# A four-layer state-space tower: transposed mode tables and taps made in the front, or inside each layer

### What is the reference?

```python
def s4_block(u, log_dt, Alog, Aim, Cre, Cim, D, Wout, bout):
    Lq = u.shape[-1]
    dt = jnp.exp(log_dt)[:, None]
    A = -jnp.exp(Alog) + 1j * Aim
    C = Cre + 1j * Cim
    dtA = A * dt
    Cd = C * (jnp.exp(dtA) - 1.0) / A
    vand = jnp.exp(dtA[:, :, None] * jnp.arange(Lq))
    K = 2.0 * jnp.real(jnp.einsum('hn,hnl->hl', Cd, vand))
    n = 2 * Lq
    y = jnp.fft.irfft(jnp.fft.rfft(u, n=n) * jnp.fft.rfft(K, n=n), n=n)[..., :Lq]
    y = y + D[:, None] * u
    y = jax.nn.gelu(y)
    z = jnp.einsum('oh,bhl->bol', Wout, y) + bout[None, :, None]
    z1, z2 = jnp.split(z, 2, axis=1)
    return z1 * jax.nn.sigmoid(z2)
```

### Which lines change?

The front no longer turns the tables, makes taps or stores either; it only makes and stores `vch`. Each layer loads `vt` alone, turns it on TensorE in eight rounds of eight channels, ScalarE copies each round to `pt`, and TensorE makes the taps of a channel as a matmul with one column. The taps are copied, turned, given the skip term D, stored to DRAM (32 KB) and read back as `t0`. In the front, the convolutions and gathers of the last two sequences follow those of the first two, and VectorE makes three groups of phases and products ahead of the row arithmetic and of the coefficients' turn. The positions have their buffer to themselves from the start, and the turns are loaded elsewhere.

```diff
-            def p_store(m):
-                i, c = m // CHUNKS, m % CHUNKS
-                sp.wait_ge(s["p_out"], 2 * m + 2)
-                load(p_dram[i][:, c * HCH * P:(c + 1) * HCH * P], pch[c].rearrange("p h t -> p (h t)"), p_stored[c])
-
-            def k_store(m):
-                i, c = m // CHUNKS, m % CHUNKS
-                sp.wait_ge(s["k_out"], m + 1)
-                for q in range(4):
-                    load(dram(k_dram, (i * D + HCH * c + q) * 2 * P + P, [[4 * 2 * P, 1], [4 * 2 * P, 4], [1, P]]),
-                         kst[32 * q:32 * q + 1, c % 2], par["k_stored"][c % 2])
-
             load_bytes(2)
             load_bytes(3)
-            context(0)
-            context(1)
             for m in range(16):
                 v_store(m)
                 if m + 4 < 16:
                     turn_load(m + 4)
+                if m == 2:
+                    context(0)
+                    context(1)
                 if m == 3:
                     rate_load(2)
                 if m == 7:
                     rate_load(3)
-                if m:
-                    p_store(m - 1)
-                    k_store(m - 1)
-                if m == 9:
+                if m == 10:
                     context(2)
                     context(3)
-                if m == 13:
-                    sp.wait_ge(s["turned"], 16)
-                    load(pos[:, :, :], dram(a["fside_BS_continuous_positions"], 0, [[0, P], [L, B], [1, L]]), s["pos_in"])
-            p_store(15)
-            k_store(15)
...
                 load(vt.rearrange("p h t -> p (h t)"), v_dram[l], s["vt_in"])
+                sp.wait_ge(s["ktt_out"], l + 1)
+                load(k_dram[l][:, P:2 * P], ktt, s["k_stored"])
+                sp.wait_ge(s["k_stored"], 16 * (l + 1))
                 if l:
                     sp.wait_ge(s["y_ps"], 4 * l)
                 else:
-                    sp.wait_ge(s["f0_ps"], 16)
-                load(pt.rearrange("p h t -> p (h t)"), p_dram[l], s["pt_in"])
-                if l == 0:
                     sp.wait_ge(s["f0t_ps"], 4)
                 load(t0, dram(k_dram, l * 2 * P * D + 1, [[1, P], [2 * P, D], [1, P]]), s["t0_in"])
...
-            def modes_out(m):
-                i, c = m // CHUNKS, m % CHUNKS
-                if i:
-                    act.wait_ge(p_stored[c], 16 * i)
-                    act.wait_ge(s["chunk_used"], m - 3)
-                for g in range(2):
-                    act.wait_ge(s["v_ps"], 2 * m + g + 1)
-                    A(pch[c][:, 8 * g:8 * g + 8, :].rearrange("p h t -> p (h t)"),
-                      ps[:, 2 + 2 * g:4 + 2 * g, :].rearrange("p a b -> p (a b)"), ACT.Copy).then_inc(s["p_out"], 1)
-
             decay(0)
+            for m in range(3):
+                sines(m)
+            act.wait_ge(s["row_dve"], 3)
+            A(row[:, 16:21], row[:, 11:16], ACT.Sin, scale=TWO_PI).then_inc(s["row_act"], 1)
             for b in range(2):
                 first_gelu(b)
             for b in range(2):
@@ -613,21 +579,19 @@
             for b in range(2):
                 context_out(b)
             decay(1)
-            for m in range(16):
+            for m in range(3, 16):
                 sines(m)
-                if m and m != 8:
-                    modes_out(m - 1)
+                if m == 5:
+                    first_gelu(2)
+                    first_gelu(3)
                 if m == 7:
-                    first_gelu(2)
-                    modes_out(7)
-                    first_gelu(3)
                     second_gelu(2)
                     second_gelu(3)
                     context_out(2)
                     context_out(3)
                     decay(2)
+                if m == 9:
                     decay(3)
-            modes_out(15)
...
+            def modes_out(l):
+                for r in range(8):
+                    act.wait_ge(s["p_ps"], l * 8 + r + 1)
+                    A(pt[:, 8 * r:8 * r + 8, :].rearrange("p h t -> p (h t)"),
+                      ps[:, 4 + 2 * (r % 2):6 + 2 * (r % 2), :].rearrange("p a b -> p (a b)"), ACT.Copy)\
+                        .then_inc(s["p_out"], 1)
+                act.wait_ge(s["kt_ps"], l + 1)
+                A(kt, ps[:, 1, 0:D], ACT.Copy).then_inc(s["kt_out"], 1)
+                act.wait_ge(s["ktt_ps"], l + 1)
+                A(ktt[:, 1:P], ps[0:D, 3, 1:P], ACT.Copy)
+                A(ktt[:, 0:1], ps[0:D, 3, 0:1], ACT.Identity, bias=dcur[:, :]).then_inc(s["ktt_out"], 1)
+
+            modes_out(0)
...
                 act.wait_ge(s["ln_var"], l + 5)
                 A(lnw[:, 3], lnw[:, 2], ACT.Sqrt).then_inc(s["ln_sd"], 1)
+                if past(l):
+                    modes_out(l)
...
-            def modes(m, g):
-                c = m % CHUNKS
-                pe.wait_ge(s["v_ready"], m + 1)
-                if m:
-                    pe.wait_ge(s["p_out"], 2 * m - 1 + g)
-                elif g:
-                    pe.wait_ge(s["ctx_row"], 2)
-                for q in range(8):
-                    ins = pe.transpose(ps[:, 2 + 2 * g + q // 4, P * (q % 4):P * (q % 4) + P],
-                                       vch[c][:, 8 * g + q].rearrange("p r n -> p (r n)"), ident)
-                ins.then_inc(s["v_ps"], 1)
-
-            def taps(m):
-                i, c = m // CHUNKS, m % CHUNKS
-                pe.wait_ge(s["rt_out"], 2)
-                pe.wait_ge(s["p_out"], 2 * m + 2)
-                if m >= 2:
-                    pe.wait_ge(s["k_out"], m - 1)
-                for g in range(4):
-                    for q in range(4):
-                        h = D * i + HCH * c + 4 * g + q
-                        ins = mm(ps[32 * q:32 * q + 32, m % 2, P * g:P * g + P], cf[:, h:h + 32], pch[c][:, 4 * g + q, :])
-                ins.then_inc(s["chunk_used"], 1)
-
-            def chunk(m):
-                modes(m, 0)
-                modes(m, 1)
-                taps(m)
-
             first_conv(0)
+            gather(0)
             first_conv(1)
+            gather(1)
             second_conv(0)
-            gather(0)
             second_conv(1)
             third_conv(0)
             third_conv(1)
-            gather(1)
+            first_conv(2)
+            first_conv(3)
             pe.wait_ge(s["tin_ready"], 1)
             pe.wait_ge(s["amp_out"], 4)
+            pe.wait_ge(s["ctx_row"], 2)
             for k in range(5):
                 for q in range(2):
                     j = 2 * k + q
-                    ins = pe.transpose(ps[:, (6, 7, 0)[j // 4], P * (j % 4):P * (j % 4) + P],
+                    ins = pe.transpose(ps[:, (6, 7, 5)[j // 4], P * (j % 4):P * (j % 4) + P],
                                        tin[:, k, q].rearrange("p a n -> p (a n)"), ident)
             ins.then_inc(s["rt_ps"], 1)
-            for m in range(16):
-                if m == 7:
-                    first_conv(2)
-                chunk(m)
-                if m == 7:
-                    first_conv(3)
-                    for b in (2, 3):
-                        second_conv(b)
-                    for b in (2, 3):
-                        third_conv(b)
-                    gather(2)
-                    gather(3)
+            gather(2)
+            gather(3)
+            for b in (2, 3):
+                second_conv(b)
+            for b in (2, 3):
+                third_conv(b)
...
+            def modes(l):
+                def taps(r):
+                    pe.wait_ge(s["p_out"], l * 8 + r + 1)
+                    for h in range(8 * r, 8 * r + 8):
+                        ins = mm(ps[:, 1, h:h + 1], pt[:, h, :], cfc[:, h:h + 1])
+                    return ins
+                pe.wait_ge(s["vt_in"], l * 16 + 16)
+                if past(l):
+                    pe.wait_ge(s["sig_done"], l * 4)
+                else:
+                    pe.wait_ge(s["f0_out"], 4)
+                    pe.wait_ge(s["ht_ffn"], 4)
+                for r in range(8):
+                    if r >= 2:
+                        pe.wait_ge(s["p_out"], l * 8 + r - 1)
+                    for q in range(8):
+                        ins = pe.transpose(ps[:, 4 + 2 * (r % 2) + q // 4, P * (q % 4):P * (q % 4) + P], vt[:, 8 * r + q, :],
+                                           ident)
+                    ins.then_inc(s["p_ps"], 1)
+                    if r == 1:
+                        pe.wait_ge(s["coef_now"], l + 1)
+                        if past(l):
+                            pe.wait_ge(s["mean_ready"], l * POOL_UNITS)
+                    if r >= 2:
+                        taps(r - 2)
+                taps(6)
+                taps(7).then_inc(s["kt_ps"], 1)
+                pe.wait_ge(s["kt_out"], l + 1)
+                if past(l):
+                    pe.wait_ge(s["cen_ready"], 12 + l * (4 - POOL_UNITS))
+                pe.nop().then_inc(s["wait_taken"], 1)
+                pe.transpose(ps[0:D, 3, 0:P], kt, ident).then_inc(s["ktt_ps"], 1)
+
+            modes(0)
...
+                if past(l):
```

(154 more changed lines are left out.)

### What did one profiled run look like?

The page is one execution under the profiler, slowest core; times in us unless marked ns, Lnnn a source line. Parts: engine busy times, 40 slices in busy tenths (PEclk is TensorE's granted clock), DMA queues, the critical chain, the costliest instruction groups (busy, mean ns, idle before and its releaser), DMA issues. The chain is left out here.

```text
span 1276.8 us, 11540 instructions
## 1 busy us (share of the span) xinstructions
PE 758.7 (59%) x4423; PEld 358.2 (28%) x4423; DVE 862.3 (68%) x1185; ACT 584.7 (46%) x528; POOL 45.7 (4%) x37
## 2 busy tenths in 40 slices
PE   6756845052625252544894893443635435789998
PEld 3344335010101110112442332423433332322222
DVE  5675075999999999986446547777676776542233
ACT  3553445898889888961401120232232312312232
POOL 0000000000000000000000001012010200000000
PEclk9877867577776767676796796676767666576798
DMA  7399079200000000002003008383744301000000
GB/s 259 75 348 368 13 249 358 88 1 0 1 0 0 1 0 0 1 0 49 0 1 131 1 1 264 133 264 132 243 152 171 92 0 18 1 0 1 8 9 16
DMA packets 66469, 110.03 MB, mean 86 GB/s; under 512 B 23344, under 2 KB 57904, under 8 KB 60664
## 3 DMA queue, kind: packets, MB, share of 16 engines
q1 hardware_dynamic: 66424, 109.44, 25.5%
HBM read 74.41 MB, written 35.01 MB: 86 GB/s over the span
## 5 line engine op out<-in xcount | busy, mean ns | idle before, releaser
L830 PE MATMUL ps<-big 128*32 128x128 f32 (+11 forms) x1456 | 376.7, 540 | 75.1 <-POOL big L529 58.4
L830 PE MATMUL ps<-big,amp 128*64 128x512 f32 x512 | 147.7, 742 | 212.8 <-DVE big L1532 212.8
L830 PEld LDWEIGHTS ps<-big 128*32 128x32 f32 (+8 forms) x1456 | 142.0, 182 | 297.7 <-issue 241.9
L1532 DVE SCALAR_TENSOR_TENSOR big<-big,prm 128x1024 f32<-128x1024 f32 x128 | 154.4, 1278 | 6.1 <-ACT big L655 5.1
L655 ACT ACTIVATE big<-xq,prm 128x1024 f32<-128x1024 f32 x128 | 134.8, 1135 | 0.3
L662 ACT ACTIVATE big<-big,cst 128x8192 f32<-128x8192 f32 x16 | 113.9, 7126 | 39.1 <-DVE big L1521 39.0
L830 PEld LDWEIGHTS ps<-big,amp 128*64 128x64 f32 x512 | 43.4, 171 | 314.6 <-DVE big L1532 199.9
L1921 DVE TENSOR_TENSOR big<-big,ps 128x512 f32<-128x512 f32 x64 | 44.0, 688 | 83.9 <-ACT big L803 83.6
L803 ACT ACTIVATE big<-ps,big 128x512 f32<-128x512 f32 x64 | 44.0, 687 | 113.4 <-PE ps L830 113.4
L1518 DVE TENSOR_SCALAR big<-xd,prm 128x1024 int32<-128x1024 f32 x128 | 94.0, 808 | 0.6
L1521 DVE TENSOR_SCALAR big<-big 128x8192 int32<-128x8192 int32 x16 | 70.8, 4427 | 0.6
(11 more groups left out here) (313 smaller groups left out, 987.5 us busy)
## 6 DMA issues: line engine op xcount, KB each, us to landing
mode_tables_t<-big SPq DMA_DIRECT2D x16, 1024.0 KB, 5.2
big<-mode_tables_t SPq DMA_DIRECT2D x4, 4096.0 KB, 13.5
big<-mode_tables SPq DMA_DIRECT2D x4, 4096.0 KB, 12.5
big<-taps SPq DMA_DIRECT2D x4, 4096.0 KB, 26.2
pos<-rates_and_turns SPq DMA_DIRECT2D x16, 512.0 KB, 7.3
big<-rates_and_turns SPq DMA_DIRECT2D x4, 2048.0 KB, 12.3
mode_tables<-xd SPq DMA_DIRECT2D x8, 1024.0 KB, 9.3
mode_tables<-xq SPq DMA_DIRECT2D x8, 1024.0 KB, 13.9
```

Source lines behind the costliest of these rows:

```text
L830: return pe.matmul(out, lhsT, rhs, start=start, stop=stop)
L1532: ins = v.scalar_tensor_tensor(w, w, prm[:, b, st + j, 13 + sc:14 + sc], qb[p][:, j, sc], ALU.mult, ALU.mult)
```

### What were the times without the change?

| what | value |
|---|---|
| median of 3 runs | 1277.9 us (1274.24 to 1301.16) |
| the profiled execution's own time, its span | 1278.61 us, 1276.8 us |
| busy: TensorE, VectorE, ScalarE | 758.7, 862.3, 584.7 us |
| mean granted TensorE clock | 0.731 of full speed |
| `big<-taps`, the load of `t0`, 4,096 KB, x4 | 26.2 us from issue to landing (median) |
| `big<-mode_tables`, the load of `pt` issued just before it, 4,096 KB, x4 | 12.5 us |
| `mode_tables_t<-big`, a store of `vch`, 1,024 KB, x16 | 5.2 us |
| `pos<-rates_and_turns`, a load of 512 KB for the phases, x16 | 7.3 us |
| ScalarE's copy of a 128x1024 turned group out of PSUM (line 605) | 1.02 us in the timeline |

### Faster or slower?

The edit cost 5.4% of the run time.

The changed kernel takes 1345.47 us (median of 4 runs, 1341.28 to 1356.56) where the kernel before takes 1277.68 us: a ratio of 1.0541, with a 95% interval of 1.0495 to 1.0587. It is 68 us slower.

The account below looks back on a forecast made before the run. The prediction took two stretches to carry the change: a front loop that no engine fills, and the layers, where the work returns. From 1278 us, less 53 in the front, plus 46 in the layers, it forecast about 1270 us, range 1238 to 1300.

Parts of the forecast that it names:

- the front win 53 us: Front's 16-group loop: relieved of turning, copying, taps and stores, the field begins near 172 us, gaining 53 us, 40 to 65.
- the four layers lose 46: Rounds between square root and products: the moved work costs 18 us in the first layer, 9.5 in each other, 46 in all.
- about 88: Front: time in us until three groups are ahead and the coefficients done; then 13 groups at 6 to 7 us.
- 64 taps are 128 instructions of, by my estimate, 0.075 to 0.123 us: TensorE in each layer: the taps take 9.6 to 15.7 us, beside 7.9 us for 64 turns.
- less 1.5 us for a warmer TensorE: Each layer: a deduction from the 11 us by which its products come later, leaving 9.5 us.
- 21 us from the square root to the products: Each layer: about 21 us of rounds after ScalarE's square root, where 10 us were before, so 11 us later.
- VectorE's recurrence would hide that: Each layer: the Toeplitz load starts after the taps, but TensorE's 17.6 us wait for VectorE's recurrence should cover it.
- The way to slower that the prediction named: Layers: one-column taps at the cold pace and a 26 us Toeplitz load outlasting the recurrence, 10 us more per layer, about 1310 us.

### Why was the prediction wrong?

**The main cause.** The change turned each layer's taps into 64 float32 matmuls, each of which loads a 128x128 table as weights for a single column. These taps cost about 100 us in all: with 7/8 of them left out the kernel took 1232.67 us (0.966 of the kernel before, where the changed kernel is 1.054), and with all of them kept but the operands exchanged (32 columns of coefficients loaded, the table's 128 columns streamed) 1244.78 us (0.973). Some 60 us of it are the clock. While the taps run, TensorE is busy for 37 of 38 us and yet granted 0.50, the 1.2 GHz level; with the same loads and 128 columns streamed instead of one, the clock rose to 1.00 after the first round and the kernel took 1282.06 us (1.000), although it streams more. The other 37 us (1282.06 less 1244.78) are the form of the taps at the higher level: 0.112 us for an instruction that loads 128 columns, 0.036 us (0.57 / 16) for one that loads 32, in four column groups.

The Trainium skill, TensorE: Matmul & The Clock Gate, section "What's actually happening", says that the throttled clock is the default and that activity releases it. The trace agrees only in part: 37 us of a busy TensorE did not release it, and columns streamed behind the same loads did. The Trainium skill, TensorEngine Tiling (Array Packing), section "When to Use Tiling", advises exchanging the stationary and the streaming operand, with column tiling, where the streamed dimension is at most 64. The trace agrees: with the exchange, sixteen tap instructions took 0.57 us instead of 3.27, part of it by the clock, 1.00 instead of 0.50.

**Right: the front gains and the layers give it back.** The prediction let the front win 53 us and the four layers lose 46. The tokenizer's wave field, which follows the front, began 42.9 us earlier. The front's loop over the remaining 13 groups began at 102.7 us, where the forecast had about 88, and took 79.8 us (102.7 to 182.5) where 84 were forecast. The coefficients were done at 93.4 us; after them VectorE waited 3.9 and 3.8 us for the gathers of the last two sequences, which the forecast does not name, and earlier 12.4 us for the first gather. That gather now stands before the convolutions of the later sequences, and TensorE waited 16.2 us there for the last of the small loads that it needs. No run isolates this.

**Wrong: the size of the loss in the layers, by the price of a tap.** The step that failed is "64 taps are 128 instructions of, by my estimate, 0.075 to 0.123 us", and with it "less 1.5 us for a warmer TensorE". An instruction took 0.213 us (109.2 us / 512), and the transposes between the taps took 0.22 us each in place of the 0.123 us that was read from the row of transposes before a layer's recurrence. That row ran at a granted clock of 1.00: the estimate took a price at the higher clock level and assumed that work as steady as this would be granted it. No row stood behind the lower bound of 0.075 us, and no run shows it; at a clock of 1.00, with 128 columns loaded and 128 streamed, an instruction took 0.112 us. The 1.5 us needed the higher level too: the products that follow a layer's rounds (eight transposes, then eight taps, eight times over) took 4.11 us with 128 columns streamed, but 6.12 us in the changed kernel, where the kernel before has 5.73. The forecast's own count was near at that level: it said 21 us from the square root to the products, and with 128 columns streamed per tap it was 23.9 us. At 0.50 it was 38.9 us. So the four layers lost 114.8 us (33.6 before the first layer's products and 81.2 over the next three periods), not 46. With 128 columns streamed they lost 52.6 us, reckoned in the same way (the field began 42.1 us earlier than in the kernel before, the last layer's products 10.5 us later). The difference, 62 us, is most of the 69 us by which the layers missed the forecast.

**Right: the Toeplitz load stays hidden.** The load of the Toeplitz operand now starts after the taps, and TensorE waits 34.0 us for it in all. The prediction held that VectorE's recurrence would hide that. Loading it early, from other data, removed the wait and gave no gain that could be seen: 1357.99 us, with the wait for VectorE back at 17.75 us in the second layer. The way to slower that the prediction named had two parts, taps at the cold pace and a Toeplitz load that outlasts the recurrence, together 10 us more per layer. The first alone carried the loss and was priced too low: the four layers lost 114.8 us where 46 were forecast, 17.2 us more per layer.

**Not forecast: the end of the kernel.** From the last layer's products to the end the profiled execution was 9.3 us shorter, with a higher granted clock in the last 203 us (0.79 after 0.74). What sets that clock there stays open.

### What carries over to other kernels?

A float32 matmul that streams one column per 128-column weight load pays for the load: here 0.213 us an instruction at a granted clock of 0.50, against 0.112 us at 1.00 with 128 columns streamed. Exchange the operands (sixteen instructions took 0.57 us instead of 3.27, with the results still to be gathered), so that the small one is loaded and the wide one streamed, before moving such work into a serial stretch. Price TensorE work by rows at the granted clock that the new stretch will have, and give the 1.2 GHz level a place in the range even where the engine will never idle. A long wait for a load is worth little if another engine's work ends later; look at the next wait behind it.

### What was not expected of the hardware?

- A busy TensorE can be kept at half speed: 37.3 of 38 us busy at 0.50, with 128x128 float32 weights loaded for one column at a time.
- At that level the streamed columns are nearly free beside the load: sixteen tap instructions took 3.27 us with one column and 3.41 us with 128.
- The pace of such pairs of load and matmul follows the clock: with 128 columns loaded and 128 streamed, an instruction took 0.213 us (3.41 / 16) at 0.50 and 0.112 us (1.79 / 16) at 1.00.
